# The relation table's stores shared between SyncE's and ScalarE's DMA queues, split at partition 64

## The chip, the cores and the metric

The kernel runs on one core of one Trainium2 chip. The metric is the device time of one execution in microseconds (us), lower is better. Times are medians of several runs; the profile is of one execution.

## What is computed

The reference is a stack of four graph networks on 3125 nodes of 64 features and 103125 edges, each behind a layer norm and with a residual. The change touches the fourth, two layers of an attention over eight relations. Cut to what matters:

```python
def _rgat_conv(x, src, dst, etype, W, Q, K, b):
    n = x.shape[0]
    hc = W.shape[-1]
    xw = jnp.einsum('ni,rio->rno', x, W)
    qn = jnp.einsum('rno,roh->rnh', xw, Q)
    kn = jnp.einsum('rno,roh->rnh', xw, K)
    alpha = jax.nn.leaky_relu(qn[etype, dst] + kn[etype, src], NEG_SLOPE)
    amax = jax.ops.segment_max(alpha, dst, num_segments=n)
    amax = jnp.where(jnp.isfinite(amax), amax, 0.0)
    ex = jnp.exp(alpha - amax[dst])
    denom = jax.ops.segment_sum(ex, dst, num_segments=n)
    attn = ex / (denom[dst] + 1e-16)
    out_j = xw[etype, src].reshape(-1, H, hc // H)
    agg = jax.ops.segment_sum(attn[:, :, None] * out_j, dst, num_segments=n)
    return agg.reshape(n, hc) + b

h = _rgat_conv(x, src, dst, edge_types, W1, Q1, K1, b1)
h = jax.nn.relu(h)
return _rgat_conv(h, src, dst, edge_types, W2, Q2, K2, b2)
```

## The kernel before

The 3125 nodes lie as NB = 25 blocks of BN = 125, one node of a block to a partition. Every network is a row of stages, each an `nc.Block` with one program per engine; a block ends for all engines when the last of the five programs has ended, and the next begins behind that.

Each layer of the relation network begins with a dense stage (`dense`, line 564), which makes a table with one row per node and relation: for each of the 25 blocks TensorE turns the block's features (line 608), ScalarE copies the turned block from PSUM to `catT` (line 630), TensorE multiplies it by the eight relations' weights and by the key and query weights (line 620), and VectorE takes the result to `rel_rows` in SBUF, `T3` in the code (`take`, lines 2110 to 2112). After every NW = 5 blocks VectorE also splits the queries (`between`, lines 2121 and 2123). Semaphores order this: ScalarE's copy of block b waits for the turn and, as `catT` has two buffers, for the product of block b - 2; TensorE's product waits for the copy and for the take of block b - 2.

`rel_rows` holds for each of 125 partitions 25 blocks of 8 rows of 68 floats (64 features and 4 key scores); the 8 rows of one node are 2176 bytes in one piece. SyncE's program is `store` (line 2125): for each slice g of five blocks it waits until those blocks are taken (`taken_b`), issues one DMA from `rel_rows` to `rel_table` in DRAM (line 2128), 125 partitions by 5 blocks by 2176 bytes, 1328 KB, and after the fifth waits until all have landed (`rel_stored`, 16 per DMA). ScalarE's program in `dense` has a hook, `act_between`, that is called behind each copy; the relation stages leave it out, the attention stages of the third network use it.

Behind the dense stage comes `relation_scores` (line 1590): GpSimd gathers rows of `rel_table` for the edges, SyncE loads masks and one-hots, TensorE and VectorE make the scores. Its first instructions are ScalarE's index copies (line 516) and VectorE's memset (line 1786). The stage pair runs twice, once per layer.

Of the kernel before, what the change touches and what calls it, by code (L numbers as in the profile page):

```python
# [22 lines left out]
D = 64  # L23
BN = 125
NB = N // BN
# [16 lines left out]
R = 8  # L42
# [12 lines left out]
def build(nc, io, out):  # L55
    ctx = ExitStack()
    with ctx:
        phase = [0]

        def sb(name, shape, dt=F32, stack=ctx, side=None):  # L60
            return stack.enter_context(nc.sbuf_tensor(f"{name}_{phase[0]}", shape, dt, side=side))
# [15 lines left out]
        rel_table = nc.dram_tensor("rel_table", [N * R, D + HR], F32, kind="Internal").ap()  # L77
# [38 lines left out]
        def link(ins):  # L116

            steps[0] += 1
            ins.then_inc(dve_step, 1)
            nc.vector.wait_ge(dve_step, steps[0])  # L120
# [35 lines left out]
        NW = 5  # L156
# [395 lines left out]
        def once(name):  # L552
            return sem(f"{name}_{phase[0]}")
# [7 lines left out]
        taken_b = Counted("blocks_taken")  # L561
# [82 lines left out]
        def bcn(ap):  # L644
            return ap.unsqueeze(1).to_broadcast([BN, NB, D])
# [404 lines left out]
        with ls:  # L1050
# [3 lines left out]
            for l in range(2):  # L1054
                weighted_sums(CAT, inv_deg, has, l == 0)

                def take(dve, b, ps, l=l):
                    return nc.vector.tensor_tensor(H[:, b, :], ps[:, 0, 0:D], bc_n[:, l, :], ALU.add)

                def between(dve, b):  # L1060
                    ready_rows(dve, b, lambda some: nc.vector.tensor_scalar(H[:, some, :], H[:, some, :], 0.0, None, ALU.max))
# [894 lines left out]
        for l in range(2):  # L1956
# [4 lines left out]
            with ls:  # L1961
# [3 lines left out]
                with xs:  # L1965
# [5 lines left out]
                    with xt:  # L1971
# [43 lines left out]
                        def store(sp, l=l):  # L2015
                            if l == 0:
                                sp.wait_ge(masks_stored, 32)
                            for g in range(NB // BG):

                                if g >= 1:  # L2020
                                    sp.wait_ge(xl_stored, 32 * g)

                                sp.wait_ge(taken_b.sem, taken_b.at((g + 1) * BG))
                                sp.dma_start(xl_table.rearrange("(b p) f -> p b f", p=BN)[:, g * BG:(g + 1) * BG, :], XLg[:, g % 2, :, :]).then_inc(xl_stored, 16)
                                sp.dma_start(xl_rows[:, g * BG:(g + 1) * BG, :], XLg[:, g % 2, :, :]).then_inc(xl_stored, 16)
                            sp.wait_ge(xl_stored, 32 * (NB // BG))

                        dense(H[:, :, :], D, [WA[:, 0, :], WA[:, 1, :]], take, before, None, store, between, take_xr, xr_taken,
                              slices=own_rows)
                        xr_taken.over(NB)  # L2030
# [60 lines left out]
        for l in range(2):  # L2091
            FR = D + HR
            ls = ExitStack()
            with ls:
                phase[0] += 1
                SCORE = sb("score", [P, NS, HR], F32, ls)
                xs = ExitStack()
                with xs:
                    XQ = sb("query_parts", [BN, NB * 3 * R * HR], BF16, xs)
                    XQv = XQ[:, :].rearrange("p (b s f) -> p b s f", s=3, f=R * HR)  # L2100
                    xt = ExitStack()
                    with xt:
                        T3 = sb("rel_rows", [BN, NB, R, FR], F32, xt)
                        Q3 = sb("queries", [BN, NB * R * HR], F32, xt)
                        Q3v = Q3[:, :].rearrange("p (b f) -> p b f", b=NB)
                        rel_stored = once("rel_stored")

                        def take(dve, b, ps, T3=T3, Q3v=Q3v):
                            v = nc.vector
                            v.tensor_copy(T3[:, b, :, 0:D], ps[:, 0, :].rearrange("p (r f) -> p r f", f=D))  # L2110
                            v.tensor_copy(T3[:, b, :, D:FR], ps[:, 1, 0:R * HR].rearrange("p (r h) -> p r h", h=HR))
                            return v.tensor_copy(Q3v[:, b, :], ps[:, 1, R * HR:2 * R * HR])

                        def between(dve, b, XQv=XQv, Q3v=Q3v):
                            if b % NW != NW - 1:
                                return
                            v = nc.vector
                            some = slice(b + 1 - NW, b + 1)
                            dve.wait_ge(taken_b.sem, taken_b.at(b + 1))
                            for k in range(3):  # L2120
                                link(v.tensor_copy(XQv[:, some, k, :], Q3v[:, some, :]))
                                if k < 2:
                                    link(v.tensor_tensor(Q3v[:, some, :], Q3v[:, some, :], XQv[:, some, k, :], ALU.subtract))

                        def store(sp, T3=T3, rel_stored=rel_stored):
                            for g in range(NB // NW):
                                sp.wait_ge(taken_b.sem, taken_b.at(NW * (g + 1)))
                                sp.dma_start(rel_table.rearrange("(b p r) w -> p b (r w)", p=BN, r=R)[:, NW * g:NW * (g + 1), :],
                                             T3[:, NW * g:NW * (g + 1), :, :].rearrange("p b r w -> p b (r w)")).then_inc(rel_stored, 16)
                            sp.wait_ge(rel_stored, 16 * (NB // NW))  # L2130

                        dense(H[:, :, :], D, [w3[:, l, :, :].rearrange("p r f -> p (r f)"), wkq[:, l, :, :, :].rearrange("p k r h -> p (k r h)")],
                              take, None, None, store, between)
                    kept = ExitStack()
                    masks = sb("masks", [P, 4, NS], F32, kept, "right")
                    relation_scores(SCORE, XQ, kept_types[:, 0, :], kept_types[:, 1, :].bitcast(F32), kept_types[:, 2, :].bitcast(F32), l, masks)
                softmax_phase(SCORE, HR, True, False, masks)
                kept.close()
                SUM = sb("sums", [BN, NB, D + HR], F32, ls)
                shared_sums(SUM, SCORE, HR, FR, stash_r, False)  # L2140
                with nc.Block() as block:
                    @block.vector
                    def _(dve):
                        v = nc.vector

                        link(v.tensor_scalar(SUM[:, :, D:], SUM[:, :, D:], TINY, None, ALU.add))  # L2146
                        link(v.reciprocal(SUM[:, :, D:], SUM[:, :, D:]))  # L2147
                        link(v.tensor_tensor(H[:, :, :].rearrange("p b (h f) -> p b h f", h=HR), SUM[:, :, 0:D].rearrange("p b (h f) -> p b h f", h=HR),  # L2148
                                             SUM[:, :, D:].unsqueeze(3).to_broadcast([BN, NB, HR, DR]), ALU.mult))
                        link(v.tensor_tensor(H[:, :, :], H[:, :, :], bcn(bc_n[:, 7 + l, :]), ALU.add))  # L2150
                        if l == 0:
                            link(v.tensor_scalar(H[:, :, :], H[:, :, :], 0.0, None, ALU.max))
                        else:
                            link(v.tensor_tensor(X[:, :, :], X[:, :, :], H[:, :, :], ALU.add))  # L2154
# [45 lines left out]
```

## Time and profile before

| | |
|---|---|
| time, median of 3 runs | 11783.1 us (11780.59 to 11820.77) |
| the profiled execution | 11784.84 us |
| its span | 11783.0 us |
| PE, DVE, ACT, POOL busy share | 63%, 62%, 20%, 46% |
| mean granted TensorE clock | 0.742 of full speed |
| first relation dense stage, from TensorE's first turn to VectorE's last work | 8654 to 8696 us |
| second one | 10214 to 10256 us |

The busy table of the profile has one entry per engine: PE is TensorE's matmuls, PEld its weight loads, DVE VectorE, ACT ScalarE, POOL GpSimd, SP SyncE; SPq and ACTq are the DMAs that SyncE and ScalarE issue, with the time that the issue took. The clock is the share of full speed that TensorE was granted. The DMA share is the mean busy share of the core's 16 DMA engines in a stretch, with GB/s beside it. The DMA view counts packets, also those under 512 B, which at these DMAs are not data rows. In a list of waits "A <- B" says that A stood idle until B released it. Times inside the span count from its start.

### The profile page before, as it was taken

To read this page: it belongs to the slowest core of one execution; us is meant where nothing else is said; L and a number is where in the kernel's file an instruction comes from. 1 tells how busy PE (TensorE), PEld (TensorE's weight loads), DVE (VectorE), ACT (ScalarE), POOL (GpSimd) and SP (SyncE) were. 2 spreads that over 40 slices of the span, in tenths; PEclk is the share of its full clock that TensorE was granted. 3 is DMA by queue.
4 is the path that set the end of the run, shared out by engine and by line. 5 is a ranking of instruction groups with operands and counts; after the bars stand their busy time and mean duration, and the time that the engine had idled before them with its cause. 6 is when DMAs were issued, how large, how long until landed. Compare 5 with 4: busy or idle time off the path is not lost. (4 is left out here: it accounts for less than half of the span.)

```text
span 11783.0 us, 162344 instructions
## 1 busy us (share of the span) xinstructions
PE 7387.2 (63%) x38295; PEld 5179.7 (44%) x38296; DVE 7299.6 (62%) x10340; ACT 2314.3 (20%) x8714; POOL 5379.3 (46%) x5641
## 2 busy tenths in 40 slices
PE   5877788677667665555457455554845555755557
PEld 4665565455555542323257233334732223622226
DVE  6665333455555555767799566779955556755558
ACT  1222444200000001111168111115910000000000
POOL 4554555455555534556300355640025553055550
PEclk8887888788878876777755677775567676967668
DMA  3233333344434436666569566664933322323333
GB/s 83 85 87 80 110 115 114 92 112 112 112 97 112 111 82 212 231 228 234 157 267 393 178 232 230 234 197 204 415 106 74 75 74 65 120 70 75 74 72 101
DMA packets 847434, 1713.98 MB, mean 145 GB/s; under 512 B 384448, under 2 KB 470131, under 8 KB 793063
## 3 DMA queue, kind: packets, MB, share of 16 engines
q1 hardware_dynamic: 462202, 1136.31, 27.4%
q0 software_dynamic: 206896, 411.57, 15.0%
q10 hardware_dynamic: 178256, 165.14, 4.1%
q8 instruction: 37, 0.61, 0.0%
q14 instruction: 43, 0.35, 0.0%
HBM read 1260.10 MB, written 452.33 MB: 145 GB/s over the span
## 5 line engine op out<-in xcount | busy, mean ns | idle before, releaser
L526 POOL DMA_INDIRECT gathered_rows<-node_table,index x2496 | 2379.9, 953 | 1883.9 <-issue 653.4
L691 PE MATMUL ps_G<-table_parts,low_onehots 125*128 125x320 bf16 x15600 | 2705.2, 335 | 327.5 <-issue 243.3
L546 PE MATMUL ps_sum<-messages,onehots 128*125 128x65 f32 (+3 forms) x13312 | 2107.4, 320 | 977.7 <-issue 631.0
L546 PEld LDWEIGHTS ps_sum<-messages,onehots 128*125 128x125 f32 x13312 | 2004.3, 235 | 1109.0 <-issue 1102.6
L526 POOL DMA_INDIRECT gathered_rows<-xl_table,index x1664 | 1577.7, 948 | 1806.0 <-issue 1022.9
L526 POOL DMA_INDIRECT gathered_rows<-rel_table,index x1456 | 1391.1, 955 | 1972.4 <-ACT index L516 992.5
L1495 PE MATMUL ps_Z<-xr,onehots_wide 125*128 x3328 | 1484.9, 604 | 1215.1 <-issue 702.1
L691 PEld LDWEIGHTS ps_G<-table_parts,low_onehots 125*128 125x128 bf16 x15600 | 1670.9, 110 | 1215.2 <-issue 339.7
L721 DVE TENSOR_TENSOR rows_by_feature<-ps_G,fifth_onehots 128x320 f32<-128x320 f32 x1040 | 507.2, 488 | 2252.3 <-remote 1663.5
L1495 PEld LDWEIGHTS ps_Z<-xr,onehots_wide 125*128 125x128 f32 x3328 | 792.5, 254 | 1907.1 <-issue 1805.5
L1543 DVE TENSOR_TENSOR z<-gathered_rows,ps_Z 128x650 f32<-128x650 f32 x832 | 671.7, 828 | 830.1 <-issue 510.0
L1664 PE MATMUL ps_W<-w,fetched_turned 64*128 64x512 f32 x416 | 420.9, 1100 | 678.9 <-issue 572.2
L1911 ACT ACTIVATE products<-kept_rows,shares_half 128x64 f32<-128x64 f32 x3328 | 817.4, 334 | 33.8 <-DMA kept_rows<-stash_a 24.8
L1555 DVE TENSOR_REDUCE scores_quad<-z 128x20 f32<-128x1280 f32 x416 | 615.6, 1480 | 0.0
L1550 DVE SCALAR_TENSOR_TENSOR z<-z,ps_att 128x1280 f32<-128x1280 f32 x416 | 614.7, 1478 | 0.0
L1515 ACT ACTIVATE score<-ps_Z 128x10 f32 (+1 forms) x832 | 149.8, 180 | 2222.3 <-remote 802.3
L701 DVE TENSOR_TENSOR low_onehots<-low_rows,ps_ids 125x1280 bf16<-125x1280 f32 (+1 forms) x416 | 476.7, 1146 | 106.3 <-DMA low_rows<-low_rows 62.1
L516 ACT ACTIVATE index<-src_all 128x8 int32 (+1 forms) x640 | 126.9, 200 | 2044.8 <-issue 1968.5
L1707 ACT ACTIVATE fetched_turned<-ps_X 64x128 f32<-64x128 f32 x208 | 56.4, 271 | 2186.5 <-remote 1092.6
L808 ACT ACTIVATE messages<-gathered_rows,weights 128x64 f32<-128x64 f32 x1664 | 419.8, 335 | 28.8 <-ACT weights L803 8.5
L724 DVE TENSOR_REDUCE gathered_rows<-rows_by_feature 128x64 f32<-128x320 f32 x832 | 404.5, 486 | 28.5
L1747 DVE TENSOR_TENSOR rows_by_type<-ps_W,onehots_type 128x544 f32<-128x544 f32 x208 | 150.8, 725 | 425.6 <-remote 331.2
(320 smaller groups left out, 7019.6 us busy)
## 6 DMA issues: line engine op xcount, KB each, us to landing
stash_a<-gathered_rows SPq DMA_DIRECT2D x208, 1300.0 KB
kept_rows<-stash_a SPq DMA_DIRECT2D x208, 1300.0 KB
onehots<-onehots_kept SPq DMA_DIRECT2D x520, 500.0 KB
onehots_turned<-onehots_turned SPq DMA_DIRECT2D x416, 250.0 KB
stash_r<-gathered_rows ACTq DMA_DIRECT2D x208, 272.0 KB
kept_rows<-stash_r SPq DMA_DIRECT2D x208, 272.0 KB
low_rows<-low_rows SPq DMA_DIRECT2D x416, 125.0 KB
onehots_kept<-onehots ACTq DMA_DIRECT2D x104, 500.0 KB
```

Of the source, the lines that this page charges most:

```text
L526: pool.indirect_dma_start(G[:, HALF * k + q, 0:width], None, table, bass.IndirectOffsetOnAxis(IDX[:, k, q:q + 1], 0)).then_inc(gathered[k] ...
L546: return nc.tensor.matmul(ps_sum[0:BN, bass.ds(at, width)], S[:, j, :], M, start=False, stop=True, skip_group_check=True)
L691: last = nc.tensor.matmul(ps_G[:, (fetch * k + g) % 2, 0:D * FIVE], OT[0:BN, k, g, a, :], HP[:, part, a, :, :].rearrange("p f b -> p (f b) ...
L701: v.tensor_tensor(OT[0:BN, k, :, :, :], LR[0:BN, k, :].rearrange("p (g e) -> p g e", e=P).unsqueeze(2).to_broadcast([BN, fetch, FIVE, P]), ...
L721: v.tensor_tensor(BR[:, (fetch * k + g) % 2, :, :], ps_G[:, (fetch * k + g) % 2, 0:D * FIVE].rearrange("p (f b) -> p f b", b=FIVE), HI[:, ...
L808: last = nc.scalar.activation(M[:, HALF * k + q, 0:D], G[:, HALF * k + q, :], ACT.Copy, scale=W[:, k, q:q + 1])
L1495: last = nc.tensor.matmul(ps_Z[:, m % 2, q, 0:PW], SW[0:BN, j % WIDE, :], XR[:, bass.ds(at[j % PAIR] * PW, PW)], start=True, stop=True)
L1543: v.tensor_tensor(Z[:, p % ZB, 2 * e:2 * e + 2, :], G[:, j:j + 2, :], ps_Z[:, e, :, 0:GW], ALU.add).then_inc(z_made.sem, 1)
L1550: v.scalar_tensor_tensor(z, z, 0.0, ps_att[:, 0:FA].unsqueeze(1).to_broadcast([P, QD, FA]), ALU.max, ALU.mult).then_inc(mult_made.sem, 1)
L1555: v.tensor_reduce(RED[:, p % 2, :, :], Z[:, p % ZB, :, 0:FA].rearrange("p c (h f) -> p c h f", f=D), AX, ALU.add).then_inc(reduced.sem, 1)
L1664: nc.tensor.matmul(ps_W[:, 0:D * R], XT[:, k % 2, :], by_type, start=True, stop=True)
L1911: nc.scalar.activation(PR[:, h % 2, q, k, :], G[:, HALF * h + q, k * D:(k + 1) * D], ACT.Copy, scale=SH[:, h % 2, q, k - DH:k - DH + 1]).t ...
```

## The change

In both relation dense stages SyncE's DMA of a slice takes partitions 0 to 63 only (D = 64). The other 61 partitions, 64 to 124, are stored by a DMA that ScalarE issues: the new hook `store_rest` is called behind each of ScalarE's 25 copies, and at b = 7, 12, 17 and 22 it waits until slice 0, 1, 2 or 3 is taken and issues its DMA; at b = 24 it does so for slice 4. All ten DMAs count on the same semaphore, and SyncE's last wait asks for twice the count. Nothing else changes.

```diff
                         def store(sp, T3=T3, rel_stored=rel_stored):
                             for g in range(NB // NW):
                                 sp.wait_ge(taken_b.sem, taken_b.at(NW * (g + 1)))
-                                sp.dma_start(rel_table.rearrange("(b p r) w -> p b (r w)", p=BN, r=R)[:, NW * g:NW * (g + 1), :],
-                                             T3[:, NW * g:NW * (g + 1), :, :].rearrange("p b r w -> p b (r w)")).then_inc(rel_stored, 16)
-                            sp.wait_ge(rel_stored, 16 * (NB // NW))
+                                sp.dma_start(rel_table.rearrange("(b p r) w -> p b (r w)", p=BN, r=R)[0:D, NW * g:NW * (g + 1), :],
+                                             T3[0:D, NW * g:NW * (g + 1), :, :].rearrange("p b r w -> p b (r w)")).then_inc(rel_stored, 16)
+                            sp.wait_ge(rel_stored, 2 * 16 * (NB // NW))
+
+                        def store_rest(act, b, ps_o, T3=T3, rel_stored=rel_stored):
+                            for g in ((b // NW - 1,) if b % NW == 2 and b >= NW else (NB // NW - 1,) if b == NB - 1 else ()):
+                                act.wait_ge(taken_b.sem, taken_b.at(NW * (g + 1)))
+                                act.dma_start(rel_table.rearrange("(b p r) w -> p b (r w)", p=BN, r=R)[D:BN, NW * g:NW * (g + 1), :],
+                                              T3[D:BN, NW * g:NW * (g + 1), :, :].rearrange("p b r w -> p b (r w)")).then_inc(rel_stored, 16)
 
                         dense(H[:, :, :], D, [w3[:, l, :, :].rearrange("p r f -> p (r f)"), wkq[:, l, :, :, :].rearrange("p k r h -> p (k r h)")],
-                              take, None, None, store, between)
+                              take, None, None, store, between, store_rest)
```

## Rows read from the trace of the kernel before

**Rows 1.** The page's first line.

```profile
span 11783.0 us, 162344 instructions
```

**Rows 2.** Busy by stretch, us (instructions): PE, PEld, DVE, ACT, POOL; clock, DMA share, GB/s.

```profile
8653.90:8695.80 41.90, 33.26 (x125) 18.33 (x125) 30.12 (x101) 6.71 (x25) 0.00 (x0) 0.92 0.24 90
8695.80:8721.50 25.70, 0.00 (x0) 0.00 (x0) 0.00 (x0) 0.00 (x0) 0.00 (x0) 0.54 0.31 119
...
10213.50:10255.90 42.40, 33.03 (x125) 18.34 (x125) 30.11 (x101) 6.71 (x25) 0.00 (x0) 0.92 0.24 89
10255.90:10281.70 25.80, 0.00 (x0) 0.00 (x0) 0.01 (x1) 0.00 (x0) 0.00 (x0) 0.54 0.31 118
```

**Rows 3.** Waits, 8640 to 8730 us: total us, times, longest. L574 opens `dense`'s block.

```profile
ACT index L516 <- PEq L574: 30.6, 1, 30.6
...
DVE score L1786 <- PEq L574: 26.3, 1, 26.3
```

**Rows 4.** Busy by stretch as in rows 2, around the first stage's stores.

```profile
8665.50:8666.00 0.50, 0.50 (x4) 0.22 (x2) 0.46 (x2) 0.00 (x0) 0.00 (x0) 1.00 0.33 118
8666.00:8666.50 0.50, 0.08 (x1) 0.00 (x0) 0.44 (x2) 0.27 (x1) 0.00 (x0) 1.00 0.31 104
...
8670.50:8671.00 0.50, 0.50 (x5) 0.32 (x4) 0.23 (x3) 0.00 (x0) 0.00 (x0) 1.00 0.34 131
...
8708.00:8720.00 12.00, 0.00 (x0) 0.00 (x0) 0.00 (x0) 0.00 (x0) 0.00 (x0) 0.50 0.33 125
8720.00:8720.50 0.50, 0.00 (x0) 0.00 (x0) 0.00 (x0) 0.00 (x0) 0.00 (x0) 0.50 0.11 39
```

**Rows 5.** The DMA view, 8664 to 8722 us.

```profile
DMA packets 3150, 6.80 MB, mean 117 GB/s; under 512 B 25, under 2 KB 25, under 8 KB 3150
...
rel_table<-rel_rows SPq DMA_DIRECT2D x5, 1328.1 KB
```

**Rows 6.** DMA view at 46, 11480, 43, 81 us (four stretches); busy time, 6480 us.

```profile
q1 hardware_dynamic: 2, 0.01, 2.3%
...
rows<-chunk_rows SPq DMA_DIRECT2D x1, 7.0 KB
...
DMA packets 10, 0.11 MB, mean 36 GB/s; under 512 B 5, under 2 KB 5, under 8 KB 5
...
q1 hardware_dynamic: 42, 0.01, 1.6%
...
DMA packets 288, 1.38 MB, mean 328 GB/s; under 512 B 32, under 2 KB 32, under 8 KB 288
...
q1 hardware_dynamic: 288, 1.38, 81.3%
...
6480.00:6488.00 8.00, 0.00 (x0) 0.00 (x0) 3.06 (x10) 0.00 (x0) 0.00 (x0) 0.50 0.32 135
```

**Rows 7.** Timeline of SyncE's first issues and of ScalarE's copies of block 7: start, us.

```profile
8664.59 0.29 SPq L2128 DMA_DIRECT2D rel_table<-rel_rows  x1
...
8664.92 0.27 ACT L630 ACTIVATE catT<-ps_t 64x125 f32<-64x125 f32 x1 [0.86 <-PE ps_t L608]
...
10224.70 0.28 SPq L2128 DMA_DIRECT2D rel_table<-rel_rows  x1
...
10225.03 0.27 ACT L630 ACTIVATE catT<-ps_t 64x125 f32<-64x125 f32 x1 [0.86 <-PE ps_t L608]
```

**Rows 8.** Timeline of SyncE's second, fourth and fifth issue in the first stage.

```profile
8671.96 0.27 SPq L2128 DMA_DIRECT2D rel_table<-rel_rows  x1
...
8686.68 3.67 SPq L2128 DMA_DIRECT2D rel_table<-rel_rows  x1
...
8694.05 7.42 SPq L2128 DMA_DIRECT2D rel_table<-rel_rows  x1
```

**Rows 9.** Timeline of VectorE's last take in each stage.

```profile
8693.84 0.18 DVE L2112 COPY queries<-ps_o 125x32 f32<-125x32 f32 x1
...
10253.95 0.18 DVE L2112 COPY queries<-ps_o 125x32 f32<-125x32 f32 x1
```

## The prediction, made before the changed kernel ran

> **What bounds the kernel now.** I read the page first for the span and for its two halves of interest, then the busy time by stretch, then the waits at the end of one relation dense stage, and at last the DMA rows of that stage. The span is 11783.0 us [rows 1]; the profiled execution took 11784.84 us, 1.7 us above the median of 11783.1. The table by stretch [rows 2] shows both relation dense stages as a pair of lines: 41.9 and 42.4 us in which TensorE, VectorE and ScalarE work, and behind each of them 25.7 and 25.8 us in which no engine does anything while the DMA engines go on at a share of 0.31. So 51.5 us of the span are pure waiting for the table's stores. The waits say the same: VectorE's first instruction of the next block waits 26.3 us and ScalarE's 30.6 us for the end of the block, and that is SyncE, whose program ends with the wait for `rel_stored` [rows 3]. In this stage, therefore, the last store sets the end, and each us by which it moves is a us of the span, as nothing else runs behind it.
>
> What sets the store's pace is in the DMA rows. The stores run from 8665.5 to 8720.2 us without a gap, at 125 GB/s and a share of 0.33 [rows 4]: about five of the sixteen DMA engines, always busy, the other eleven unused. The count of packets says it exactly [rows 5]: 3150 packets for five DMAs are 5 x 625 rows (125 partitions by 5 blocks, 2176 bytes each) and 25 packets under 512 B, so each DMA closes with one small packet on each engine it used, five of them. An engine thus carries 25 partitions x 5 blocks x 5 slices = 625 rows in 54.7 us: 87.5 ns for a row (24.9 GB/s). As the busy share is no less than five sixteenths, the five engines themselves are full; it isn't a limit that they share.
>
> **How many engines a transfer gets.** The change leaves the bytes alone and alters the partition count of each DMA, so the sum turns on this count. The same reading of small packets gives it for other transfers [rows 6]: `rows<-chunk_rows`, one partition of 7 KB, is 2 packets, one of data and one small: one engine. `row_masks`, 5 partitions: 10 packets, 5 small, five engines. `chunk_rows<-rows`, 7 partitions, three DMAs: 42 packets, 21 of data and 21 closing ones, seven engines each. Two DMAs of 128 partitions: 288 packets, 32 small, sixteen engines each. And 125 partitions give five, in the table's store as in the load of `xl_again`, which has one flat run per partition and no dimension of five blocks, and shows the same share of 0.32. Each count is the largest divisor of the partitions up to 16; none is a mere spreading of what there is (125 would then use all sixteen). On that reading SyncE's 64 partitions go to 16 engines and ScalarE's 61, a prime, to one. The Trainium skill, "DMA: Bandwidth & Descriptors", section "Why a DMA increments its semaphore by 16 and not by 1", has it as a rule: a DMA from SP or ACT runs on the largest number of engines up to 16 that divides both sides' slowest dimension. The five counts of this trace agree; none here has 61, and by that page the sum would be the one below.
>
> **The change part by part.** SyncE's five DMAs, shortened to 64 partitions: 4 partitions x 5 blocks = 20 rows per engine and slice, 100 in all on each of the 16 engines (8.8 us of work per engine over the stage). ScalarE's five new DMAs: 61 x 5 = 305 rows per slice, 1525 in the stage, all on one engine, which, whichever it is, also carries 100 of SyncE's, as those use all sixteen. So the fullest engine has 1625 rows in place of 625. It starts as before: SyncE's first slice is issued when five blocks are taken, and ScalarE's first issue comes behind its copy of block 7, which ends at 8665.19 and 10225.30 us, only 0.6 us after SyncE's issues at 8664.59 and 10224.70 [rows 7]: ScalarE runs ahead of VectorE, so the "three blocks" cost nothing.
>
> Does that engine ever run dry? SyncE's fourth issue before the change takes 3.67 us and its fifth 7.42 us [rows 8], where an unhindered one takes 0.29 us [rows 7]. When the fifth is let go (8701.5 us), 18.7 us of stores are left, 214 rows of each engine; when the fourth is let go (8690.35 us), 500 rows had been issued to each engine and 24.85 us / 87.5 ns = 284 served: 216 left. The issuing queue is thus held until some 215 rows are outstanding on an engine. ScalarE will be held likewise: its first issue until 305 - 215 = 90 rows are served (about 8 us), the following ones each for the better part of 305 rows (26.7 us). Behind the held issue on ScalarE's queue stand its next copies to `catT`, behind these TensorE's matmuls, then VectorE's copies and SyncE's next slice: the blocks will come in five bursts. But five blocks take only 7.4 us (SyncE's first two issues are 7.37 us apart [rows 7, 8]), less than the 215 rows = 18.8 us in hand at each release, so the engine stays fed. The two blocks before the last issue take less still. The waits for `taken_b` at b = 7, 12, 17 and 22 are met when ScalarE gets there; the one at b = 24 costs ScalarE nothing that counts. The issues themselves (0.3 us unhindered) and the second half of the count that SyncE waits for are hidden behind the same engine.
>
> The sum: 1000 rows more on the one engine x 87.5 ns = 87.5 us per stage, twice 175.0 us. All of it is on the path, since the stage's end is the store's end both before and after; computing, which ends earlier, is stretched by ScalarE's holds to some 100 us of the 142 and stays covered. Against the profiled execution: 11784.8 + 175.0 = 11959.8; against the median, 11783.1 + 175.0 = **11958 us** (+1.5%).
>
> Bounds. A lone engine's pace isn't in the trace. The slowest half microseconds of the stores gave 104 GB/s over five engines, 20.8 GB/s each or 105 ns a row, the fastest 131, or 83 ns [rows 4]. With 105 ns and all 1625 rows in a line: 170.0 us instead of 54.7, +115.3, twice +230.6: 12014 us. With 83 ns and SyncE's rows in the gaps: 0.6 us for the later start + 1525 x 83 ns = 127.2 us, +72.5, twice +145: 11928 us. I take 87.5 ns as the mean over a whole stage in which the engine was always busy. Below nothing isn't possible for this term once one engine has 1525 rows. The granted clock in the idle stretch is 0.54 now [rows 2]; a longer wait doesn't lower it further, and I count nothing for it.
>
> **Rivals.** (a) Not slower: the 61 partitions are spread over all sixteen engines, like 128. Then a slice of 1.36 MB takes 3.4 us at the rate of the 128-partition DMAs (328 GB/s at a share of 0.81, 403 GB/s while busy [rows 6]), and the stage ends with the last slice: VectorE's last take ends at 8694.02 and 10254.13 [rows 9], plus 0.3 us for the issue and 0.6 to the first bytes (8664.59 to 8665.5 now [rows 4, 7]) and 3.4: 8698.3 instead of 8720.2, 21.9 us, twice 43.8: 11739 us, -0.4%. It decides if the engines follow the bytes and not the partitions' divisor; 125 on five speaks against it. In the Trainium skill, "DMA: Bandwidth & Descriptors", section "Rules for kernel authors", a transfer in disjoint partition halves is called not worth it because both halves spray across all sixteen engines. The table's store at a share of 0.33 contradicts that for 125 partitions; by that rule the time would be this rival's. (b) No change: the count of five comes from the five blocks, and both queues share five engines: the same 625 rows per engine, 11783 us. The flat load of `xl_again` at 0.32 and the 128-partition DMAs with sixteen speak against it. (c) Slower still: ScalarE's queue holds fewer rows than SyncE's, fewer than 7.4 us of work (some 85 rows). Then the engine stands idle while the next five blocks are computed, at worst 7.4 us at four places of both stages: +59 us more, 12017 us. Both queues are of one kind in the page, so I hold it unlikely. That all waiting were removed, the largest gain there could be, is the 51.5 us of rows 2, 0.44%.
>
> **How the numbers follow.** One engine for the 61, which holds the forecast: 0.90. Rival (a) 0.05, (b) 0.03, (c) 0.02. The range from 11928 to 12014 us is that of the forecast's two bounds; it leaves out (a), (b) and (c), a tenth together, and what lies beyond the bounds. A measurement of this kernel can tell about 0.5%, 59 us, from no change. Slower by more: the forecast and (c), 0.92. Within 0.5%: (a) and (b), 0.07, as even (a) gains less than 59 us. Faster by more: 0.01, for what I haven't seen.
>
> **What would show it.** Right: in each relation stage 85 small packets instead of 25 (5 x 16 + 5 x 1), a DMA share near 1/16 for most of it, about 25 GB/s, the last store some 142 us after the first, ScalarE's issues of about 8 us and then 20 us and more, VectorE's takes in five bursts. All other stretches unchanged. Wrong: a share well above 1/16 after the last take (a), five sixteenths (b), gaps in the DMA row between bursts (c), or ScalarE issues of 0.3 us, which would say that its queue doesn't hold it, with the same end.

## The result and the profile after

The changed kernel takes 11958.6 us (median of 6 runs, 11941.5 to 11972.5) against 11783.7 for the kernel before (median of 6 runs, 11780.6 to 11820.8); the ratio, with its 95% interval in brackets, is 1.0143 [1.0127, 1.0158], slower by 1.4%. (The two medians alone give 1.0148, inside that interval.) The forecast was 11958 us, within 11928 to 12014. The profiled execution took 11964.67 us, 6 us above the median, with a span of 11962.8.

The table by stretch of the changed kernel, which answers to [rows 2]; the columns are the same.

```profile
8666.20:8764.00 97.80, 41.93 (x125) 22.15 (x125) 30.12 (x101) 6.34 (x25) 0.00 (x0) 0.66 0.19 50
8764.00:8820.80 56.80, 0.00 (x0) 0.00 (x0) 0.00 (x0) 0.00 (x0) 0.00 (x0) 0.50 0.11 34
10305.00:10400.00 95.00, 41.21 (x125) 21.92 (x125) 29.97 (x101) 6.34 (x25) 0.00 (x0) 0.68 0.19 50
10400.00:10459.50 59.50, 0.00 (x0) 0.00 (x0) 0.15 (x1) 0.00 (x0) 0.00 (x0) 0.50 0.11 34
```

The same 125 matmul and 25 copy instructions are now spread over 98 and 95 us instead of 42, and the stretch in which nothing but DMA works has grown from 26 to 57 and 59 us, at 34 GB/s instead of 119. TensorE's busy time rose too, from 33.3 to 41.9 us at a mean granted clock of 0.66 instead of 0.92; that is covered, as the block ends with the last store. Here is the DMA view of the first stage, 8664 to 8821 us, which answers to [rows 5]; q1 is SyncE's queue, q10 ScalarE's.

```profile
DMA packets 3211, 6.81 MB, mean 43 GB/s; under 512 B 85, under 2 KB 85, under 8 KB 3210
...
q1 hardware_dynamic: 1680, 3.48, 10.2%
q10 hardware_dynamic: 1530, 3.32, 5.6%
...
rel_table<-rel_rows SPq DMA_DIRECT2D x5, 680.0 KB
rel_table<-rel_rows ACTq DMA_DIRECT2D x5, 648.1 KB
```

85 small packets, as 5 x 16 + 5 x 1; q1 has 5 x (320 rows + 16), q10 5 x (305 rows + 1). (The one packet left over of the 3211 is on another queue.) So each of ScalarE's DMAs closed with one small packet: one engine. The stores' pace and end, in busy time by stretch (to [rows 4]):

```profile
8678.00:8678.50 0.50, 0.50 (x4) 0.22 (x2) 0.43 (x3) 0.00 (x0) 0.00 (x0) 1.00 0.26 74
...
8690.00:8700.00 10.00, 0.00 (x0) 0.00 (x0) 0.00 (x0) 0.00 (x0) 0.00 (x0) 0.51 0.06 25
...
8770.00:8819.50 49.50, 0.00 (x0) 0.00 (x0) 0.00 (x0) 0.00 (x0) 0.00 (x0) 0.50 0.07 25
8819.50:8820.00 0.50, 0.00 (x0) 0.00 (x0) 0.00 (x0) 0.00 (x0) 0.00 (x0) 0.50 0.06 22
8820.00:8820.50 0.50, 0.00 (x0) 0.00 (x0) 0.00 (x0) 0.00 (x0) 0.00 (x0) 0.50 0.00 0
```

Between SyncE's bursts the DMA share is 0.06 to 0.07, one sixteenth, and the rate 25 GB/s: one engine, at just the pace that each of the five had. It never falls to zero between 8678.1 and 8819.9 us: 141.8 us for 1625 rows, 87.3 ns each.

The waits at the end of the stage, to [rows 3], and ScalarE's timeline, to [rows 7, 8]: its DMA issues (ACTq) and the first copies behind them. Both are of the changed kernel.

```profile
ACT index L516 <- PEq L574: 64.2, 1, 64.2
DVE score L1786 <- PEq L574: 57.3, 1, 57.3
```

```profile
8677.36 0.49 ACTq L2135 DMA_DIRECT2D rel_table<-rel_rows  x1
...
8684.72 15.82 ACTq L2135 DMA_DIRECT2D rel_table<-rel_rows  x1
8700.65 0.43 ACT L630 ACTIVATE catT<-ps_t 64x125 f32<-64x125 f32 x2 [15.66 <-issue]
...
8707.75 20.48 ACTq L2135 DMA_DIRECT2D rel_table<-rel_rows  x1
8728.33 0.43 ACT L630 ACTIVATE catT<-ps_t 64x125 f32<-64x125 f32 x2 [20.32 <-issue]
...
8735.24 21.06 ACTq L2135 DMA_DIRECT2D rel_table<-rel_rows  x1
8756.40 0.43 ACT L630 ACTIVATE catT<-ps_t 64x125 f32<-64x125 f32 x2 [20.90 <-issue]
8762.19 20.45 ACTq L2135 DMA_DIRECT2D rel_table<-rel_rows  x1
```

In this stage ScalarE's issues are held for 16 to 21 us, except the first (in the second stage for 16 to 25), and the copies stand behind them; still VectorE's last work is over 57 us before the block ends, so the stores and not the copies set its end.

Where the span's 179.8 us are: from the first issue of a store to VectorE's first instruction of the next block (line 1786) the first stage took 8722.1 - 8664.6 = 57.5 us before and takes 8821.2 - 8677.0 = 144.2 after, the second 57.5 and 144.3. That is 86.7 + 86.8 = 173.5 us. The other 6.3 lie in stretches that the change doesn't touch: 12.4 us ahead of the first stage, -8.2 between the two, +2.1 behind. The whole times of the changed kernel differ by more than that from run to run (the six span 31 us), so the experiments are read by the stage's time first and by the ratio beside it.

### The profile page after: what moved, and what is told of

Same layout as the page of the kernel before. It is cut to its first block and busy times, and to the rows that moved or that the text cites. A ratio compares the mean times of both kernels' runs of the same rounds, so it can differ in the third digit from the quotient of the medians.

```text
span 11962.8 us, 162354 instructions
## 1 busy us (share of the span) xinstructions
PE 7430.5 (62%) x38295; PEld 5202.2 (43%) x38296; DVE 7300.8 (61%) x10340; ACT 2308.8 (19%) x8714; POOL 5362.3 (45%) x5641
## 5 line engine op out<-in xcount | busy, mean ns | idle before, releaser
L701 DVE TENSOR_TENSOR low_onehots<-low_rows,ps_ids 125x1280 bf16<-125x1280 f32 (+1 forms) x416 | 476.7, 1146 | 105.8 <-DMA low_rows<-low_rows 57.5
```

Source lines behind the costliest of these rows:

```text
L701: v.tensor_tensor(OT[0:BN, k, :, :, :], LR[0:BN, k, :].rearrange("p (g e) -> p g e", e=P).unsqueeze(2).to_broadcast([BN, fetch, FIVE, P]), ...
```

## Experiments

The theory: a store's time goes by the rows of the DMA engine that has most of them, and the number of engines of a DMA is the largest divisor of its partitions up to 16, whatever queue issues it. The rivals: ScalarE's held queue and the copies behind it cost the time; two DMAs per slice, or two halves on two queues, cost as such. In the table each ratio has its 95% interval in brackets, and the rows on the fullest DMA engine are worked out by the theory, with the engines of the smaller DMA taken to be among those of the larger one. The kernel before took 11764.4 us beside the first four runs and 11643.2 beside the last three; each ratio is against the kernel before that ran beside it on the same chip. "Stage" is the time from the first store's issue to line 1786, first and second stage.

| run | stores of a slice | most rows on an engine, per stage, by the theory | stage, us | ratio to before |
|---|---|---|---|---|
| before | SyncE 125 | 625 | 57.5, 57.5 | 1 |
| changed | SyncE 64, ScalarE 61 | 1625 | 144.2, 144.3 | 1.0143 [1.0127, 1.0158] |
| e1 | SyncE 64 and 61 | 1625 | 145.8, 145.7 | 1.0140 [1.0117, 1.0162] |
| e2 | ScalarE 125 | 625 | 57.5, 57.4 | 0.9996 [0.9983, 1.0008] |
| e3 | SyncE 63, ScalarE 62 | 950 | 89.0, 88.0 | 1.0063 [1.0040, 1.0086] |
| e4 | SyncE 112, ScalarE 13 | 200 | 37.5, 37.5 | 0.9969 [0.9957, 0.9981] |
| e5 | SyncE 112 and 13 | 200 | 36.4, 36.4 | 0.9963 [0.9951, 0.9975] |
| e6 | SyncE 65, ScalarE 60 | 225 | 36.9, 37.0 | 0.9964 [0.9950, 0.9978] |
| e7 | as e4 | 200 | 37.5, 37.6 | 0.9972 [0.9962, 0.9982] |

**e1: both halves on SyncE's queue.** Against the changed kernel; `store_rest` and its place in the call of `dense` go too.

```diff
                                 sp.dma_start(rel_table.rearrange("(b p r) w -> p b (r w)", p=BN, r=R)[0:64, NW * g:NW * (g + 1), :],
                                              T3[0:64, NW * g:NW * (g + 1), :, :].rearrange("p b r w -> p b (r w)")).then_inc(rel_stored, 16)
+                                sp.dma_start(rel_table.rearrange("(b p r) w -> p b (r w)", p=BN, r=R)[64:BN, NW * g:NW * (g + 1), :],
+                                             T3[64:BN, NW * g:NW * (g + 1), :, :].rearrange("p b r w -> p b (r w)")).then_inc(rel_stored, 16)
```

> The same split at 64, but SyncE issues both DMAs of a slice; ScalarE issues none. Theory (the 61 partitions sit on one engine, whichever queue): 1625 rows x 87.3 ns = 142 us of stores per stage again, +87 us per stage, 11958 us; ScalarE's copies are not held, so VectorE's takes end some 39 us after they start, as before the change. Rival (the cost is ScalarE's held queue, with the copies behind it): back at 11784 us. On the depth of a queue: if it goes by the queue, SyncE's last issue is let go 18.8 us before the end, as in the kernel before; if it goes by the number of engines, about 37 us before, as ScalarE's is in the changed kernel.

1.0140 and 146 us: as slow as the changed kernel, with one engine at work late in the stage, now on SyncE's queue. VectorE's last work of the stage is over 31 us after the first issue, against 87 in the changed kernel; it waits the rest at the block's end. First e1's busy time late in the stage, then its timeline, then its wait:

```profile
8750.00:8780.00 30.00, 0.00 (x0) 0.00 (x0) 0.00 (x0) 0.00 (x0) 0.00 (x0) 0.50 0.07 25
...
8781.00:8781.50 0.50, 0.00 (x0) 0.00 (x0) 0.00 (x0) 0.00 (x0) 0.00 (x0) 0.50 0.07 26
```

```profile
8665.52 0.69 DVE L2110 COPY rel_rows<-ps_o 125x512 f32<-125x512 f32 x1 [0.31 <-PE ps_o L620]
```

```profile
DVE score L1786 <- PEq L574: 114.6, 1, 114.6
```

114.6 us here and 57.3 in the changed kernel, with nearly the same stage (145.8 and 144.2 us): the holds on ScalarE moved VectorE's idle time about, and cost nothing that shows. The queue rival, which had 11784 us, falls. On the queue's depth: SyncE's issues are held now. Its fifth DMA of 64 partitions and the fifth of 61, in e1's timeline:

```profile
8718.32 26.29 SPq L2128 DMA_DIRECT2D rel_table<-rel_rows  x1
8744.65 2.07 SPq L2130 DMA_DIRECT2D rel_table<-rel_rows  x1
```

The last is let go at 8746.7 us and the bytes stop at 8781.5, so 34.8 us or some 400 rows were then outstanding on the engine, where SyncE's queue held some 215 before. So the depth doesn't belong to the queue alone. But the hold itself stands on the DMA of 64: when that is let go, at 8744.6, only some 120 rows were outstanding on that engine, and the 305 of the DMA of 61 follow in 2.07 us. That isn't what a queue held at a fixed count of rows would do.

**e2: the whole slice from ScalarE's queue.** SyncE only waits; `store_rest` stores partitions 0 to 124.

```diff
-                            for g in range(NB // NW):
-                                sp.wait_ge(taken_b.sem, taken_b.at(NW * (g + 1)))
-                                sp.dma_start(rel_table.rearrange("(b p r) w -> p b (r w)", p=BN, r=R)[0:D, NW * g:NW * (g + 1), :],
-                                             T3[0:D, NW * g:NW * (g + 1), :, :].rearrange("p b r w -> p b (r w)")).then_inc(rel_stored, 16)
-                            sp.wait_ge(rel_stored, 2 * 16 * (NB // NW))
+                            sp.wait_ge(rel_stored, 16 * (NB // NW))
...
-                                act.dma_start(rel_table.rearrange("(b p r) w -> p b (r w)", p=BN, r=R)[D:BN, NW * g:NW * (g + 1), :],
-                                              T3[D:BN, NW * g:NW * (g + 1), :, :].rearrange("p b r w -> p b (r w)")).then_inc(rel_stored, 16)
+                                act.dma_start(rel_table.rearrange("(b p r) w -> p b (r w)", p=BN, r=R)[0:BN, NW * g:NW * (g + 1), :],
+                                              T3[0:BN, NW * g:NW * (g + 1), :, :].rearrange("p b r w -> p b (r w)")).then_inc(rel_stored, 16)
```

> One DMA of all 125 partitions per slice, as before the change, but ScalarE issues it, at the places of the changed kernel. Theory: five engines, 625 rows each, 55 us per stage; ScalarE is held by several us at the fourth and fifth issue, which five engines with that much in hand cover; 11784 us, within 5 us. Rival (ScalarE's held queue is what costs): 30 us or more per stage, 11845 us or later. Depth: 18.8 us before the end if it goes by the number of engines, 37 us if by the queue.

No change, to the tenth of a us in the stage. With five engines ScalarE's queue and its place behind the copies are free; e2's DMA view has the row of the kernel before, on the other queue:

```profile
DMA packets 3150, 6.80 MB, mean 117 GB/s; under 512 B 25, under 2 KB 25, under 8 KB 3150
...
q10 hardware_dynamic: 3150, 6.80, 30.9%
```

ScalarE's fifth issue in the second stage was held 7.47 us, from 10233.8 on; the next block began at 10262.2, so with the 1.9 us that lay between the last bytes and that in the kernel before, about 19 us or 218 rows per engine were left, near the 214 of SyncE's queue with five engines. In the first stage it was let go at 8685.8, about 21 us or 240 rows before the end. One engine: some 400 rows (SyncE in e1) and 427 (ScalarE in the changed kernel: let go at 8782.6, end 8819.9); five: 214 to 240. So what is outstanding goes with the number of engines and not with the queue.

**e3: the cut one partition lower.** In all four places D becomes 63.

```diff
-                                sp.dma_start(rel_table.rearrange("(b p r) w -> p b (r w)", p=BN, r=R)[0:D, NW * g:NW * (g + 1), :],
+                                sp.dma_start(rel_table.rearrange("(b p r) w -> p b (r w)", p=BN, r=R)[0:63, NW * g:NW * (g + 1), :],
...
-                                act.dma_start(rel_table.rearrange("(b p r) w -> p b (r w)", p=BN, r=R)[D:BN, NW * g:NW * (g + 1), :],
+                                act.dma_start(rel_table.rearrange("(b p r) w -> p b (r w)", p=BN, r=R)[63:BN, NW * g:NW * (g + 1), :],
```

> The changed kernel with the cut moved by one partition: SyncE stores 63, ScalarE 62. Theory (largest divisor up to 16): 9 engines with 7 partitions each, 35 rows per slice, and 2 engines with 31 each, 155 rows; the fullest engine has 5 x 190 = 950 rows x 87.3 ns = 82.9 us, 28 us more than before the change, 11840 us; 55 small packets per stage (5 x 9 + 5 x 2). Rival (two DMAs on two queues cost as such, the partition count doesn't matter): 11958 us. Rival (61 was slow for another reason than its engine count): no value between.

The stage is 31 us longer than before, where 28 were expected, and the interval of the ratio, 1.0040 to 1.0086, holds the expected 1.0048. The value lies between the kernel before and the changed one, so both rivals fall. First e3's DMA view of the first stage, then its busy time late in the stage:

```profile
DMA packets 3180, 6.80 MB, mean 76 GB/s; under 512 B 55, under 2 KB 55, under 8 KB 3180
```

```profile
8710.00:8715.00 5.00, 0.00 (x0) 0.00 (x0) 0.00 (x0) 0.00 (x0) 0.00 (x0) 0.50 0.13 50
```

55 small packets, 5 x 9 + 5 x 2, and in the tail two sixteenths at 50 GB/s. One partition across the cut takes away 55 of the 87 us per stage. The 950 rows count the two engines of the 62 among the nine of the 63; on engines of their own they would be 775 rows, 68 us of stores, and the stage some 13 us longer than before rather than 31. What the 3 us beyond the sum are was not followed up.

**e4: the cut at 112.** As e3, with 112 for 63.

```diff
-                                act.dma_start(rel_table.rearrange("(b p r) w -> p b (r w)", p=BN, r=R)[D:BN, NW * g:NW * (g + 1), :],
+                                act.dma_start(rel_table.rearrange("(b p r) w -> p b (r w)", p=BN, r=R)[112:BN, NW * g:NW * (g + 1), :],
```

> The changed kernel with the cut at 112: SyncE stores 112 partitions, ScalarE 13. Theory: 16 engines with 7 partitions each and 13 engines with one each, 40 rows per slice and engine, 3.5 us; the stage ends with the last slice, 22 us before that of the kernel before, twice: 11740 us, -0.37%; 145 small packets per stage. Rival (a split over two queues costs as such): 11784 us or later.

Faster than the kernel before by 0.31%, and the stage is shorter by 20.0 us rather than 22. The stage is no longer the fullest engine's rows (200 would be 17 us): each slice is stored before the next is ready, and the last issue comes 29.4 us after the first, so only the last slice's store stands behind the computing. The view of e4's first stage, and the busy time of its last slice:

```profile
DMA packets 3270, 6.80 MB, mean 181 GB/s; under 512 B 145, under 2 KB 145, under 8 KB 3270
```

```profile
8683.00:8683.50 0.50, 0.00 (x0) 0.00 (x0) 0.43 (x3) 0.00 (x0) 0.00 (x0) 1.00 0.67 209
...
8684.50:8685.00 0.50, 0.00 (x0) 0.00 (x0) 0.00 (x0) 0.00 (x0) 0.00 (x0) 1.00 0.86 200
...
8686.50:8687.00 0.50, 0.00 (x0) 0.00 (x0) 0.00 (x0) 0.00 (x0) 0.00 (x0) 0.50 0.94 326
...
8688.50:8689.00 0.50, 0.00 (x0) 0.00 (x0) 0.00 (x0) 0.00 (x0) 0.00 (x0) 0.50 0.14 52
...
8683.00:8689.50 6.50, 0.00 (x0) 0.00 (x0) 0.97 (x4) 0.00 (x0) 0.00 (x0) 0.70 0.72 209
```

145 small packets: 5 x 16 + 5 x 13. The last slice takes 5.9 us, not 3.5: sixteen engines at once reach 200 to 330 GB/s on these rows and end unevenly. By the last line, a share of 0.72 of sixteen engines over 6.5 us is 75 us of engine time for 625 rows, an estimate of 120 ns for a row against the 87 ns of an engine among five.

**e5, e6 and e7: which of it counts, the second queue or the divisor.** e5 is e1 with 112 in place of 64, e6 is e3 with 65 in place of 63, e7 is e4 again, all on one chip. Of e5 and e6, against the changed kernel:

```diff
+                                sp.dma_start(rel_table.rearrange("(b p r) w -> p b (r w)", p=BN, r=R)[112:BN, NW * g:NW * (g + 1), :],
+                                             T3[112:BN, NW * g:NW * (g + 1), :, :].rearrange("p b r w -> p b (r w)")).then_inc(rel_stored, 16)
```

```diff
-                                act.dma_start(rel_table.rearrange("(b p r) w -> p b (r w)", p=BN, r=R)[D:BN, NW * g:NW * (g + 1), :],
+                                act.dma_start(rel_table.rearrange("(b p r) w -> p b (r w)", p=BN, r=R)[65:BN, NW * g:NW * (g + 1), :],
```

> The cut at 112 again, but SyncE issues both DMAs of a slice and ScalarE none. Theory (only the engine count of each DMA matters): as with two queues; the last slice takes about 6 us, the stage from the first issue to the next block 37.5 us plus one issue of 0.3 us, 20 us less than before the change in each stage, 0.33% faster than the kernel before. Rival (the gain needs the second queue): 57 us per stage, no change.

> The changed kernel with the cut at 65, one partition from the change's own: SyncE stores 65, ScalarE 60. Theory: 13 engines with 5 partitions and 15 engines with 4, at most 45 rows per slice and engine; 140 small packets per stage; no hold on either queue; 37 to 39 us per stage, 0.33% faster than the kernel before. Rival (halves over two queues cost as such, whatever the partition count): 1.4% slower, as with the cut at 64.

> The cut at 112 over both queues once more, beside the two others on one chip: 37.5 us per stage and 0.3% faster than the kernel before; within 0.1% of the two others by the theory.

All three gain, 0.37%, 0.36% and 0.28%, with intervals that overlap, and none of them reaches 1: each beats the kernel before and, by its ratio, the changed one. e5 needs no second queue and has the shortest stage, 36.4 us, where 37.8 were expected, and 21.1 less than before; that its whole time is shorter than that of the two others is not shown. e6 is the change itself with its cut moved up by one partition, and instead of 1.4% slower it is 0.36% faster. Its DMA view:

```profile
DMA packets 3265, 6.80 MB, mean 184 GB/s; under 512 B 140, under 2 KB 140, under 8 KB 3265
```

140 = 5 x (13 + 15): 65 partitions on 13 engines, 60 on 15. Two queues, near halves, and no loss: the rival that halves over two queues cost as such falls.

## Why the prediction was right, and where a step of it was not

**The engine count.** 61 on one engine and 64 on sixteen, read from the small packets of other transfers, is shown by 85 small packets and by a share of one sixteenth. The runs add 63 on 9, 62 on 2, 65 on 13, 60 on 15, 112 on 16 and 13 on 13. The rule of the Trainium skill, "DMA: Bandwidth & Descriptors", section "Why a DMA increments its semaphore by 16 and not by 1", agrees with all of them.

**The pace of a lone engine.** The nearest row, 87.5 ns with five engines busy, was the right one to take: 87.3 measured. SyncE's 100 rows on the same engine count in full, as 141.8 us are 1625 rows at that pace; at 1525 a row would have needed 93 ns, and the rate between SyncE's bursts is 25 GB/s, 87 ns. The bounds of 83 and 105 ns weren't needed.

**The sum.** 87.5 us per stage were forecast and 86.7 and 86.8 came; all of it on the path, as the block's end goes by the last store. That the median lies within 1 us of the forecast is in part luck: the untouched stretches alone moved by 6 us in the profiled execution, and by the interval of the ratio the change costs 150 to 186 us, with 175 forecast.

**The step that failed** is the hold on ScalarE's queue: "until some 215 rows are outstanding on an engine", with a first issue of about 8 us and then most of 26.7 us. The first issue took 0.49 us, the second 15.8, the others 20 to 21, and some 400 rows were outstanding when one was let go. Five engines in use had given the 215; with one the queue holds nearly twice as many on it. That the hold is let go at a count of rows at all isn't shown: in e1 it ends with some 120 outstanding. The blocks came in four bursts and not five, and VectorE's last take ended 85 us after the first issue where I had 100. The sum didn't hang on it, since a fuller queue only makes a dry engine less likely; e1, without any hold on ScalarE, takes no less time (145.8 us per stage).

**The rivals.** (a), 61 partitions spread over all engines, was not so. But its price is what a good cut brings: 21.9 us per stage were worked out, 20 to 21 measured in e4 to e7, the rest being the rate of sixteen engines on these rows, 5.9 us for a slice where I had taken 3.4 from DMAs with longer rows. (b) fell with the packet counts, (c) with a DMA row without gaps. The sentence of the Trainium skill weighed there, "DMA: Bandwidth & Descriptors", section "Rules for kernel authors", that a transfer in two partition halves isn't worth it as both spray across all sixteen engines, doesn't hold for this table: 125 partitions as one DMA use five engines, and two DMAs of 112 and 13 beat it by 0.37% [0.25, 0.49] from a single queue. That a second issuing queue adds no bandwidth, which the same section has, agrees with e5 beside e7.

## What to carry to other kernels

Before a transfer on these two queues is cut, look at the largest divisor up to 16 of each piece's partition count, which gave the number of engines at every count tried here: 61, a prime, puts the whole piece on one of the sixteen engines, and moving the cut up by one partition turned a loss of 1.4% into a gain of 0.36%. The number can be read from a trace, as each DMA of these two queues closes with one packet under 512 B on each engine that it used, and the DMA share says the same in sixteenths. Where the partition count is bad, cut it into counts that divide well, from one queue if that is simpler; who issues it mattered little here, with 64 and 61 (1.0140 and 1.0143) as with 112 and 13 (0.9963 and 0.9972).

## What the runs showed of the hardware that was not expected

The rows that are outstanding on the fullest engine when a stage's last issue is let go are more, the fewer engines its DMA uses: 400 to 427 with one (SyncE in e1, ScalarE in the changed kernel), 214 to 240 with five, on both queues. With two, e3's last issue is let go at 8697.3 us in the first stage, 25 us or some 290 rows before the end, and at 10273.7 in the second, 21 us or some 245 rows before it. The spread within one kernel, and e1's hold on the DMA of 64, say that a count of rows isn't the whole of it. What sets these numbers is open; no run was made for it.

Sixteen engines are not sixteen times one, which would be 400 GB/s: at rows of 2176 bytes one engine writes 25 GB/s, two 50, five 125, sixteen 200 to 330 in the last slice of e4. And e5, with both DMAs on SyncE's queue, ends a stage 1.1 to 1.2 us earlier than e7 with two queues, in each of the two stages; why is open.
